# Long-convolution transforms split into even and odd tokens by one radix-2 step, with every engine's stage order restated in eighths of a chunk slot

### What is the reference?

```python
x = x + attn_a(layernorm(x))   # Mamba2 scan (4 heads of 64, state 64) + gated rmsnorm, then an MLP of 512 with silu
x = x + ffn(layernorm(x))      # 128x128 product of values rounded to a 6-bit grid by blocks of 32, plus bias
x = x + attn_b(layernorm(x))   # long convolution, below
x = x + ffn(layernorm(x))      # the same product once more

def attn_b(x, W1, b1, W2, b2):                       # L = 2048
    filt = gelu(pos_embedding(L, 64) @ W1 + b1) @ W2 + b2
    x_fft = fft.rfft(x, n=2 * L, axis=1)
    f_fft = fft.rfft(filt[None], n=2 * L, axis=1)
    return fft.irfft(x_fft * f_fft, n=2 * L, axis=1)[:, :L, :]
```

### Which lines change?

Each 512-token transform becomes one radix-2 step: tokens are stored by even and odd places, and two transforms with 256 frequencies each (even, odd) are made on TensorE; VectorE adds and subtracts their results to give the two halves of the spectrum. The same is done backwards ahead of the inverse (`fold`). The constant matrices have half their size. The filter's spectra are made in early slots, the masking with `PICK` moves into the filter's bias. All stages of all engines get positions in eighths of a slot, one for each block. Accumulators and products of `convolve` move out of the buffers `XC` and `ZT` into the space of `FILT`.

```diff
-        G = sb("G", [P, S, 2, 2, 2, P])
+        G = sb("G", [P, 2, 2, 2, 2, P])
+        ZS = sb("ZS", [P, 2, 2, 2 * D])
+        FB2P = sb("FB2P", [P, NBK, D])
-        PE_SS, PE_ROWS, PE_TURN, PE_UP0, PE_UP1, PE_DOWN0, PE_DOWN1, PE_QUANT, PE_FFN, PE_DFT = (
-            3, 3, 7, 7, 8, 8, 10, 13, 14, 20)
-        PE_FILTER, ACT_FILTER = (9, 10, 11, 12), (9, 10, 11, 12)
...
+        STEP, LAST_SLOT = 8, 29 * 8
+        PE_F2 = (11, 13, 19, 19)
+        PE_FILTER = (21, 23, 24, 24, 26, 33, 38, 40)
+        PE_FFN = (91, 127, 168, 208)
+        PE_DFT0 = (115, 150, 215, 226)
+        PE_DFT1 = (117, 151, 223, 228)
+        PE_SS = (44, 75, 109, 144)
+        PE_QUANT = (84, 122, 151, 205)
+        PE_WEIGHT = 53
+        DVE_WEIGHTS = (6, 28)
+        DVE_CONV0 = (121, 154, 202, 215)
+        DVE_CONV1 = (122, 158, 202, 231)
+        DVE_VF = (22, 32, 35, 36)
...
+            def filter_spectrum(i):                                   # VectorE
+
+                dve.wait_ge(f3_psum, 2 * (i + 1))
+                dve.wait_ge(v_even, i + 1)
+                odd = F3_B[i % 2][1]
+                dve.tensor_tensor(VF[:, i, 0], VF[:, i, 1], odd, ALU.add).then_inc(v_spec, 1)
+                dve.tensor_tensor(VF[:, i, 1], VF[:, i, 1], odd, ALU.subtract).then_inc(v_spec, 1)
...
+            def block_spectrum(i):                                    # VectorE
+
+                dve.wait_ge(s1_even, i + 1)
+                dve.wait_ge(s1_psum, 2 * (i + 1))
+                order.add(dve.tensor_tensor(ZS[:, 0], ZS[:, 1], DFT_B[1], ALU.add))
+                acc_done['z'] = order.value
+                dve.tensor_tensor(ZS[:, 1], ZS[:, 1], DFT_B[1], ALU.subtract).then_inc(s1_taken, 1)
...
             def convolve(i, h):
-                dve.wait_ge(s1_psum, n + 1)
-                z, v, acc, (direct, cross) = DFT_B[h], VF[:, i, h], ACC[:, h], (PR[:, 2 * h], PR[:, 2 * h + 1])
+                if h == 0:
+                    block_spectrum(i)
+                z, v, acc, (direct, cross) = ZS[:, h], VF[:, i, h], ACC[:, h], (PR[:, 0], PR[:, 1])
...
+            def fold():
+
+                dve.wait_ge(dve_order, max(acc_done[0], acc_done[1]))
+                dve.tensor_tensor(FOLD[:, 0], ACC[:, 0], ACC[:, 1], ALU.add).then_inc(acc_ready, 1)
+                dve.tensor_tensor(FOLD[:, 1], ACC[:, 0], ACC[:, 1], ALU.subtract).then_inc(acc_ready, 1)
...
-            def filter_spectrum(n):                                   # ScalarE
-                act.activation(VF[:, i, h].rearrange("p r n -> p (r n)"), F3_B[n % PART][:, :],
-                               ACT.Copy, scale=PICK[:, 0, i:i + 1]).then_inc(v_spec, 1)
+            def filter_even(i):                                       # ScalarE
+                act.activation(VF[:, i, 1], F3_B[i % 2][0], ACT.Copy).then_inc(v_even, 1)
+
+            def block_even(i):
+                act.activation(ZS[:, 1], DFT_B[0], ACT.Copy).then_inc(s1_even, 1)
...
-            def block_dft(i):
-                for h in range(2):
-                    for s in range(S):
-                        for q in range(2):
-                            for r in range(2):
-                                mm = pe.matmul(DFT_B[h][:, r, q * P:(q + 1) * P], G[:, s, h, q, r, :], N3[:, s, :],
-                                               start=(s + q + r == 0), stop=(s + q + r == S + 1))
-                    mm.then_inc(s1_psum, 1)
+            def block_dft(i, e):
+                for h in range(2):
+                    for g in range(2):
+                        for r in range(2):
+                            mm = pe.matmul(DFT_B[e][:, r, g * P:(g + 1) * P], G[:, e, h, g, r, :], N3[:, 2 * h + e, :],
+                                           start=(h + g + r == 0), stop=(h + g + r == 3))
+                mm.then_inc(s1_psum, 1)
...
-                if c == NBK:
-                    pe.wait_ge(filt_ready, NBK)
-                    pe.wait_ge(ld_dft, 32)
-                    pe.wait_ge(wq_ready, 1)
-                    pe.transpose(O_B[:, 0:D], QW[:, :], IDENT).then_inc(wqt_psum, 1)
+                if t == PE_WEIGHT:
+                    weight_turn()
...
+            for e in range(2):
+                pe.wait_ge(acc_ready, e + 1)
                 for u in range(2):
-                    for s in range(HALF):
-                        for q in range(2):
-                            for r in range(2):
-                                mm = pe.matmul(INV_B[u][:, o:o + D], GI[:, h, q, r, u * HALF + s, :],
+                    for g in range(2):
+                        for r in range(2):
+                            mm = pe.matmul(INV_B[u][:, e * D:(e + 1) * D], GI[:, g, r, 2 * u + e, :],
```

More of the change, by code:

```diff
@@ L3 @@
 import itertools
+from collections import Counter
 import numpy as np
@@ L276, in build, with tokens_of @@
[L276 to L283, removed]
+        def tokens_of(s):
+            h, e = divmod(s, 2)
+            return slice(h * PT + e, (h + 1) * PT, 2)
+        STEP, LAST_SLOT = 8, 29 * 8
+        PE_STATE = 0
+        PE_SCAN = 0
+        PE_BC = -21
+        PE_XTURN = -14
@@ new lines, in build @@
+        PE_UP1 = (59, 105, 130, 183)
+        PE_DOWN0 = (65, 105, 142, 187)
+        PE_ROWS = (47, 80, 112, 145)
+        PE_WEIGHT = 53
+        ACT_XN = -8
+        ACT_BN = -7
+        ACT_SQ = 30
+        ACT_SX = -23
+        ACT_RAW = -31
+        ACT_SZ = -8
+        ACT_SBC = -18
+        ACT_GROUP = (2, 15, 22)
+        ACT_GELU = (2, 6, 9, 17)
+        ACT_WEIGHT = 61
+        ACT_TURN = (60, 99, 117, 175)
+        ACT_N3 = (110, 151, 200, 209)
+        ACT_HAT = (74, 112, 149, 192)
@@ new lines, in build @@
+        ACT_NORM = (54, 98, 115, 170)
+        ACT_UP0 = (60, 103, 118, 175)
+        ACT_UP1 = (60, 105, 121, 186)
+        ACT_MS = (49, 91, 114, 161)
+        ACT_QUANT = (90, 114, 167, 202)
+        DVE_CARRY = 0
+        DVE_COLLECT = 0
+        DVE_DECAYS = -13
+        DVE_CTE = -8
+        DVE_GATED = 1
+        DVE_WEIGH = -10
+        DVE_CONVX = -30
+        DVE_GROUP = (2, 4, 13)
+        DVE_FB = (10, 14, 16, 17)
+        DVE_WEIGHTS = (6, 28)
+        DVE_FFN = (95, 120, 156, 195)
@@ new lines, in build @@
+        DVE_LN3 = (100, 120, 159, 202)
+        DVE_SELECT = (99, 134, 159, 225)
+        DVE_GATE = (44, 73, 111, 136)
+        DVE_HROWS = (44, 84, 112, 142)
+        DVE_QA = (70, 108, 144, 178)
+        DVE_QB = (70, 110, 152, 178)
+        DVE_NORM = (46, 90, 116, 152)
+        DVE_CONV0 = (121, 154, 202, 215)
+        DVE_CONV1 = (122, 158, 202, 231)
+        DVE_MLP = (67, 106, 138, 173)
+        POOL_IN = -12
+        POOL_BIAS = (5, 13, 44, 49)
+        POOL_PAIRS = (99, 121, 130)
+        POOL_GATE = (44, 76, 111, 127)
@@ new lines, in build, with chunk, pair @@
+        POOL_NORM = (51, 89, 116, 144)
+        POOL_MLP = (59, 104, 121, 147)
+        POOL_LN3 = (105, 125, 149, 209)
+        POOL_FFN = (72, 105, 134, 165)
+        POOL_ROOT2 = (74, 105, 137, 189)
+        POOL_QUANT = (83, 112, 138, 198)
+        DVE_VF = (22, 32, 35, 36)
+        ACT_FEVEN = (25, 25, 28, 35)
+        ACT_EVEN = (117, 162, 205, 217)
+        def chunk(t, first, c0):
+            c, r = divmod(t - first, STEP)
+            return [c] if r == 0 and c0 <= c < C else []
+        def pair(t, first, j0):
+            j, r = divmod(t - first, 2 * STEP)
+            return [j] if r == 0 and j0 <= j < PAIRS else []
@@ L285, in blocks_of, with due @@
+        def due(t, table):
+            return [i for i, s in enumerate(table) if s == t]
         def blocks_of(a):
@@ L496, in _ @@
             inputs(0)
[L497 to L517, removed]
+            for t in range(LAST_SLOT):
+                for i in due(t, POOL_BIAS):
+                    add_bias(i)
+                for i in due(t, POOL_PAIRS):
+                    filter_pair(i)
+                for j in pair(t, POOL_IN, 1):
+                    inputs(j)
+                for i in due(t, POOL_GATE):
+                    gate_root(i)
+                for i in due(t, POOL_NORM):
+                    h_root(i)
+                for i in due(t, POOL_MLP):
+                    mlp_residual(i)
+                for i in due(t, POOL_LN3):
+                    ffn_root(i)
+                for i in due(t, POOL_FFN):
+                    ffn_residual(i, X1, x1_ready, i + 1)
+                for i in due(t, POOL_ROOT2):
+                    mlp_root(i)
+                for i in due(t, POOL_QUANT):
+                    quantised(i)
             ffn_residual(LAST, XSEL[:, :, :], x3_ready, 2)
@@ L878, in convolve @@
-                order.then(dve.tensor_tensor(cross[:, 1], z[:, 0], v[:, 1], ALU.mult))
+                    dve.wait_ge(dve_order, acc_done['z'])
+                else:
+                    dve.wait_ge(s1_taken, i + 1)
+                if acc_done.get(1 - h):
+                    dve.wait_ge(dve_order, acc_done[1 - h])
+                z, v, acc, (direct, cross) = ZS[:, h], VF[:, i, h], ACC[:, h], (PR[:, 0], PR[:, 1])
```

(197 more changed lines are left out.)

437 lines of the change are left out of this document (182 added, 255 removed).

### What did one profiled run look like?

How to read it: one execution, slowest core, us unless ns; L and a number is a source line. 1 busy time by engine, 2 the same in 40 slices (tenths; PEclk the granted TensorE clock), 3 DMA queues, 4 the chain that set the end, 5 groups by cost and what they waited for, 6 DMA issues and landing times.

```text
span 300.8 us, 4663 instructions; the slowest of 8 cores (293.5 to 300.8 us)
## 1 busy us (share of the span) xinstructions
PE 231.5 (77%) x1573; PEld 198.8 (66%) x1573; DVE 186.9 (62%) x539; ACT 110.3 (37%) x274; POOL 84.7 (28%) x87
## 2 busy tenths in 40 slices
PE   0437999886289799989739999899886994919924
PEld 0425767475167569988627899899676884919923
DVE  2337888479995966435908844270939758571594
ACT  0265666874216573332214612052605253001011
POOL 7023230050403473001080920127071633120022
PEclk9999889999869999995969999699996997887995
DMA  4841980370301122100000000025000000000001
GB/s 105 186 72 55 225 303 25 91 162 0 106 2 52 52 54 52 56 0 4 17 0 0 2 0 2 0 47 235 3 0 0 0 3 0 2 0 0 2 1 35
DMA packets 11671, 14.71 MB, mean 49 GB/s; under 512 B 3456, under 2 KB 7744, under 8 KB 11328
## 3 DMA queue, kind: packets, MB, share of 16 engines
q1 hardware_dynamic: 10464, 14.33, 17.3%
q10 hardware_dynamic: 1184, 0.08, 0.3%
HBM read 14.08 MB, written 0.33 MB: 48 GB/s over the span
## 4 chain that ended last, share of the span: by engine, by line
PE 43%; issue 26%; POOL 9%; DVE 8%; ACT 7%; DMA 4%; ACTq 1%; DVEq 0%; POOLq 0%
PE bank L1496 12%; PE bank L1360 5%; DMA CBC<-in_L_attn_a_conv_b_dram 4%; PE bank L1317 3%; PE bank L1446 3%; PE bank L1456 2%; POOL WX L403 2%; PE bank L1601 2%; PE bank L1325 2%; POOL X L482 1%; PE bank L1399 1%; PE bank L1401 1%; PE bank L1344 1%; POOL rs L418 1%; PE bank L1262 1%
## 5 line engine op out<-in xcount | busy, mean ns | idle before, releaser
L1496 PE MATMUL bank<-reg,G 128*128 128x128 f32 x256 | 36.7, 316 | 15.0 <-ACT reg L1121 15.0
L1496 PEld LDWEIGHTS bank<-reg,G 128*128 128x128 f32 x256 | 36.2, 231 | 15.5 <-issue 15.5
L1360 PE MATMUL bank<-FILT,G 128*128 128x128 f32 x256 | 30.1, 276 | 0.0
L1360 PEld LDWEIGHTS bank<-FILT,G 128*128 128x128 f32 x256 | 29.4, 192 | 0.3 <-issue 0.2
L723 DVE TENSOR_TENSOR HS<-HD_,bank 64x256 f32<-64x256 f32 x16 | 6.6, 414 | 31.2 <-PE bank L1401 30.3
L403 POOL TENSOR_TENSOR WX<-XN,DWT 128x512 f32<-128x512 f32 x8 | 11.9, 1490 | 43.6 <-ACT XN L1052 43.6
L1399 PE MATMUL bank<-MT,XDT 128*64 128x128 f32 x128 | 22.3, 312 | 1.2 <-issue 1.2
L689 DVE TENSOR_TENSOR_SCAN ES<-rows,MK 128x512 f32<-128x512 f32 x16 | 20.3, 1266 | 2.8 <-DMA rows<-decay_rows 2.8
L418 POOL TENSOR_TENSOR rs<-var,NEGH 128x4 f32<-128x4 f32 x9 | 10.9, 1211 | 38.0 <-DVE flags L792 37.1
L633 DVE SCALAR_TENSOR_TENSOR XC<-XR,CW,XC 128x256 f32<-128x256 f32 x48 | 21.4, 512 | 0.3 <-ACT XC L1021 0.3
L418 POOL TENSOR_TENSOR rgate<-gvar,NEGH 128x4 f32<-128x4 f32 x4 | 4.1, 1018 | 54.1 <-DVE gvar L750 54.1
(11 more groups left out here) (173 smaller groups left out, 518.6 us busy)
## 6 DMA issues: line engine op xcount, KB each, us to landing
rows<-decay_rows SPq DMA_DIRECT2D x16, 256.0 KB, 4.2
rows<-decay_rows SPq DMA_DIRECT2D x16, 128.0 KB, 3.9
G<-in_dft_dram SPq DMA_DIRECT2D x1, 2048.0 KB, 9.5
rows<-in_idft_dram SPq DMA_DIRECT2D x1, 2048.0 KB, 7.5
X<-in_tokens_dram SPq DMA_DIRECT2D x4, 256.0 KB, 11.8
reg<-in_pos_dram SPq DMA_DIRECT2D x1, 512.0 KB, 7.5
W<-in_L_attn_a_mlp_w_dram SPq DMA_DIRECT2D x2, 256.0 KB, 4.1
WI<-in_L_attn_a_W_in_dram SPq DMA_DIRECT2D x1, 322.0 KB, 7.0
```

What stands on the lines that cost most here:

```text
L1360: mm = pe.matmul(F3_B[k][:, o:o + P], G[:, s, h, q, r, :], FILT[:, i, s, :], start=(s == 0), stop=(s == S - 1))
L1496: mm = pe.matmul(DFT_B[h][:, r, q * P:(q + 1) * P], G[:, s, h, q, r, :], N3[:, s, :], start=(s + q + r == 0), stop=(s + q + r == S + 1))
```

### What were the times without the change?

| | before |
|---|---|
| time, median of 2 runs | 306.33 us (305.56 to 307.1) |
| the profiled execution | 302.66 us, span of its slowest core 300.8 us |
| spans of the 8 cores | 293.5 to 300.8 us, mean granted TensorE clock 0.894 to 0.911 |
| TensorE (PE) busy | 231.5 us, 77% of the span |
| VectorE (DVE) busy | 186.9 us, 62% |
| ScalarE (ACT) busy | 110.3 us, 37% |
| GpSimd (POOL) busy | 84.7 us, 28% |
| chain that ended last | PE 43%, issue 26%, POOL 9%, DVE 8%, ACT 7%, DMA 4% |

### What did the forecast say?

The prediction took TensorE to bound the kernel where the change acts. From 306 us it took 11 us net for the filter's transforms and 13 us behind the scan, giving 282 us, between 272 and 293.

### Faster or slower?

Faster: a run takes 17.3% less time than it did.

| | before | after |
|---|---|---|
| time, median | 304.85 us (10 runs) | 251.66 us (11 runs) |
| ratio, 95% interval | | 0.827 [0.823, 0.831] |
| the profiled execution | 302.66 us, span 300.8 us | 249.84 us, span 248.0 us |
| TensorE busy | 231.5 us, 77% | 190.4 us, 77% |
| VectorE busy | 186.9 us, 62% | 198.6 us, 80% |

The forecast was 282 us (272 to 293), so the gain of 53 us is more than twice the 24 forecast (from 306).

What follows compares the result with a forecast made beforehand.

Steps and rivals of the forecast that it cites:

- 11 us gained up to the end of the scan: Through the scan: 18 to 22 us saved later against 7 to 10 us longer early, about 11 us net.
- That TensorE bounds the kernel where the transforms lie, and that the step halves them: Filter's, blocks' and inverse transforms: TensorE is the bound there; radix-2 halves their 30.1, 36.7 and 7.3 us.
- 7 to 10 us of longer time where the filter's transforms come back: Between about 60 and 90 us: half the filter's transforms return, with about 6 us of new VectorE sums; 7 to 10 us longer.
- the 80% busy share: Between about 60 and 90 us: TensorE and VectorE both busy about 80%, 52 and 51 of 65 us.
- 18 to 22 us saved from the ninth chunk to the end of the scan: Between 100 and 210 us: all 30 us of filter transforms leave, other waits keep some, 18 to 22 us saved.
- 3 to 5 us, all behind the scan: Behind the scan: third block's transform goes behind the last block's quantised product, whose chain no longer waits; 3 to 5 us.
- That other waits would keep part of a smaller work's gain: Where the filter's transforms leave, 100 to 210 us: other waits keep some of the 30 us, leaving 18 to 22.
- 13 us behind the scan: Tail behind the scan: gains from the second and third transforms and the new order, the end even; about 13 us.
- 13 to 15: Behind the scan: halving the second and third transforms gives 10 us, the third's new place another 3 to 5.
- the end, forecast even: Kernel's end: last transform's 4.7 us and inverse's 2.7 gained, all given back by serial sums, first half's products and fold.
- Nothing for the time ahead of the first chunk's scan: Ahead of the first chunk's scan: the forecast's sum has no term for this stretch.
- The strongest way to the other side: Early stretch grows 20 us or more and VectorE becomes last wait behind the scan: 305 us; chances 0.05 within 2%, 0.02 slower.

### Why the prediction had the side right and the size wrong

The forecast was 282 us, with 11 us gained up to the end of the scan and 13 behind it. Measured were 251.7 us, with 49 and 4.

The main cause of the 53 us is the new order of all stages, the early place of the filter's transforms included, together with the halved transforms, whose free time it lets the engines use. Neither alone reaches half of the gain. With TensorE's transform work halved and nothing else changed, the kernel took 293.3 us, 12 less than before. With the new order and every transform product issued twice it took 280.2, 25 less. The other 17 us come only with both.

From the old order the way goes by steps. With half the work and the filter's transforms also moved to chunks 3 and 4 the kernel took 283.0 us. With two numbers more, which let GpSimd quantise a block ahead of the next block's norm root, it took 269.1. The whole change takes 251.7 us, although it has 12 us more of VectorE work. By these steps about 12 us come from less work, 10 from the filter's place and 31 from the rest of the change, of which 14 are shown with GpSimd's order at that one stage. The rest is mainly the order, but holds changed waits and buffers too, which no run separates.

- **That TensorE bounds the kernel where the transforms lie, and that the step halves them: the halving came, the bound did not stay.** TensorE's transforms went from 74.1 to 38.7 us in all. But between the ninth chunk and the end of the scan VectorE, busy 53 of 101 us before, became the bound, at 54 of 57 us.
- **7 to 10 us of longer time where the filter's transforms come back: wrong.** The stretch from the first chunk to the ninth went from 70.4 to 69.9 us. TensorE had stood idle for 15 us there. In the changed kernel with the transforms put back late the stretch took 71 us, the same. They did not even add their length to TensorE's busy time: the other 376 instructions of the stretch took 60.5 us at a granted clock of 0.88 without them and 53.4 us at 0.98 beside them, so that 15.9 us of transforms raised it by 8.8 us. The forecast had the 80% busy share before it and still priced the filler at half or more of its length. When the transform products were issued twice in the new order, the second 15.7 us did cost, 14 us, as no idle time was left.
- **18 to 22 us saved from the ninth chunk to the end of the scan, as 30 us of filter transforms leave and other waits keep some of them: this is the step that failed, by half and more.** 44 us were saved (101.4 to 57.2). The sum went by TensorE's work alone, and took the waits as something that only eats gains. In fact the change also took waits away. VectorE had waited 40 us for TensorE in this stretch and waits 1.3 us in all now. The forecast gave the new positions 3 to 5 us, all behind the scan. With every transform product issued twice in the new order, this stretch still took only 59 us: here it is the order and the filter's place, not the halving, that brought the 44.
- **That other waits would keep part of a smaller work's gain: right for the old order only.** There TensorE's idle time rose from 9 to 19 us when 18 us of its work went, as it stood for 8.8 us at one transpose, with a scan behind it whose inputs were ready for most of that time. The Trainium skill, "Trainium Architecture — The Big Picture", section "Inside one NeuronCore", has each engine with an instruction stream of its own, joined to the others by semaphores alone; the trace of the old order with half the work and the early filter agrees, as GpSimd's 11 us of waiting for VectorE held up TensorE's transpose and the scan behind it for 9.
- **13 us behind the scan: 4.2.** Two terms missed, and this miss went against the others: without it the time would have been 9 us further from the forecast. From the end of the scan to the last block's quantised product 7.4 us were gained (54.5 to 47.1), where halving two transforms and the new place of the third were to bring 13 to 15. The second block's transform took 6.6 us at a granted clock of 0.58, and not the 5.1 of half its length before (10.2); and VectorE is busy for 40.7 of the 47.1 us there (38.5 of 54.5 before), with 5.5 us of that block's sums and products on the chain (between 186.5 and 193.7) ahead of the last block's steps. How the rest divides is not shown. And the end, forecast even, lost: from that product to the end of the inverse it takes 25.6 us (208.6 to 234.2) instead of 23.0 (264.6 to 287.6). It holds the third block's transform too. The chain of the changed kernel shows more (start, length, what; L1643 are the blocks' transforms, L963 to L989 VectorE's sums and products for them, L998 the sums ahead of the inverse, L1735 the inverse):

```profile
208.57 4.12 PE bank L1643 x32
212.79 0.70 DVE ZS L963
213.52 0.55 DVE ZS L965
214.07 0.60 DVE FILT L978
...
218.18 0.70 DVE FILT L988
...
219.51 0.69 DVE ZS L963
...
225.37 0.70 DVE FILT L988
226.09 0.70 DVE FILT L989
226.82 0.70 DVE XC L998
227.65 5.47 PE bank L1735 x24
```

 The third block's products (from 212.8 us) now stand on VectorE ahead of the last block's (from 219.5), and the inverse starts 10.2 us after the last transform; before, it started at once. Without the new sums it still started 8.0 us after it and the kernel took 250.0 us. So the serial products are most of that wait, not the sums.
- **Nothing for the time ahead of the first chunk's scan: 3.9 us were gained there** (38.3 to 34.4). In the new order with full work it starts at 34.0, in the old order with half the work at 37.8, so this comes with the rest of the change and not with the halving; no run shows with what of it.
- **The strongest way to the other side, an early stretch 20 us longer and VectorE as the last wait behind the scan: only its second half came about, in part.** Behind the scan VectorE is the larger part of the chain, 39 of 86 us against 31 for TensorE (25 against 45 of 91 before), but 4.2 us were gained there. The early stretch grew only in the old kernel with the full transforms moved early in lumps: 22 us longer (71 to 93), 25 us shorter later, and 306.4 us in all, no change.

What stays open is what brings the other 17 us (269.1 to 251.7). In the profiled runs, which are 18 apart, 6 lie ahead of the first chunk's scan, 8 from there to the ninth chunk and 10 from it to the end of the scan, and between 5 and 6 are lost behind it. Neither the order of each stage nor the changed waits and buffers were put back by themselves.

### What carries over to other kernels?

Read an engine's idle time in the stretch that work moves into, not only its busy share where the work leaves: up to that idle time the work may be free, and beyond it nearly every microsecond costs. Where several engines run fixed programs over overlapping blocks, look for the one that waits for the next block with the last block's work behind it, and follow that wait through the others; here two numbers in the order of an engine that is busy a third of the time were worth 14 us. When a change both lightens an engine and reorders it, price the two together, since the second decides how much of the first arrives.

### What did the hardware show that was not expected?

TensorE's granted clock fell where it had less to do. In the stretch behind the scan its mean was 0.84 before, with TensorE busy for 70% of the time, and 0.76 after, at 59%. The 32 instructions of a block's transform took 3.7 us at 1.00, and 6.6 us at 0.58 (start and end, length, PE and weight-load busy us for the transform matrix, granted clock, DMA share and rate):

```profile
153.00:158.00 5.00, 3.74 (x32) 3.65 (x32) 1.00 0.51 184
179.00:187.00 8.00, 6.63 (x32) 6.46 (x32) 0.58 0.01 3
```

1.00 is 2.4 GHz, and 0.58 a stretch mostly at the lower level of 1.2 GHz. In the 5 us ahead of the first TensorE was busy all the time, in the 5 us ahead of the second (175 to 180) for 1.5. The inverse, after 10 us without work for TensorE, ran in a stretch at 0.60 and took 337 ns for each instruction, against 275 at 1.00 before. The Trainium skill, "TensorE: Matmul & The Clock Gate", section "What's actually happening", says that the throttled state is the default and activity releases it; these rows agree. So part of the halving was given back: the blocks' transforms and the inverse, halved in number, went from 44.0 to 23.0 us and not to 22.0, and the single transform at 179 us lost 2.9 us on the chain.

The other way round, work put into idle time sped up the work beside it. The stretch from the first chunk to the ninth, first with the filter late and then with it early, in the same order otherwise:

```profile
35.40:105.80 70.40, 60.45 (x376) 46.36 (x375) 54.13 (x117) 41.81 (x91) 21.04 (x15) 0.88 0.22 55
34.40:104.30 69.90, 69.27 (x504) 56.98 (x504) 56.94 (x125) 44.18 (x95) 19.88 (x15) 0.98 0.26 58
```

128 instructions more, and 8.8 us more of busy time, where the transforms by themselves are 15.9 us; the mean clock over the eight cores was 0.91 and 0.99.

The clock of the old kernel with half the work shows the loss too. Its mean over the span was 0.83 to 0.87 on the eight cores, against 0.89 to 0.91 for the full work. From 38 to 109 us, where hardly any transform lies, the mean over the cores was the same (0.88 in both); from 109 to 205 us it fell from 0.93 to 0.87: more gaps, and slower products between them.

The order also set how long VectorE took for one of its operations, the product with the gate (16 of each kernel, before and after; shortest, median and longest in ns):

```profile
L742 DVE TENSOR_TENSOR GB<-YT,ZT x16: 406/410/1486, 42.0 to 211.2; 128x256 f32<-128x256 f32 x16
L836 DVE TENSOR_TENSOR GB<-YT,ZT x16: 406/409/424, 37.9 to 167.6; 128x256 f32<-128x256 f32 x16
```

Before, five of the sixteen took 1.26 to 1.49 us, and these are the five that had one of GpSimd's operations on 128x512 elements beside them; the others, and all sixteen of the changed kernel, had none and took 0.41 to 0.42. That is 4.7 us of VectorE's time. What it is worth in the kernel's time no run shows.
